# Two dense graph layers on one core: warm-up products, piecewise loads, a redrawn VectorE order, and an end in smaller parts

### What is the reference?

```python
def layer0(x, adj, W, b):
    return adj @ (jnp.einsum('ni,oi->no', x, W) + b)
def layer1(x, adj, W, b):
    deg = adj.sum(axis=1)
    dis = (deg + 1e-8) ** (-0.5)
    return ((dis[:, None] * adj * dis[None, :]) @ x) @ W.T + b
x = _layernorm(x + layer0(x, adj, W0, b0), axis=-1)
x = _layernorm(x + layer1(x, adj, W1, b1), axis=-1)
```

### What was edited?

- Begin: nine products of a constant tile (`gath_lo` filled with ones) run on TensorE ahead of the data. `x` is laid out partition by partition on the host; its first block comes over ScalarE's queue and is rounded by VectorE. Three chunks instead of two come in pieces (`EARLY`), and feature loads are merged.
- VectorE's order in row 0 (degree additions left for later), row 1 (`first`) and row 8 (`features`), with ScalarE's roots and normalisation moved to match.
- End: the last chunk's products are made in four parts of 256 columns; the blocks 0 and 1 get their linear products and their finish before the last part; VectorE writes block 3, and block 2 is stored from ScalarE's queue.

```diff
-EARLY = 2
+EARLY = 3
+WARM = 9
+PART = WIDE // 2
...
# sync queue
-                for q in range(EARLY * JB):
-                    k, j = divmod(q, JB)
-                    sp.dma_start(rows[:, q, :], x_v[k, :, j, :]).then_inc(piece_loaded[q], 16)
-                    sp.dma_start(half(raw, k, j, WIDE), adj_t[0, k, :, j, :]).then_inc(piece_loaded[q], 16)
-                for k in range(EARLY, CH):
-                    sp.dma_start(rows[:, k * JB:(k + 1) * JB, :], x_v[k]).then_inc(x_loaded[k - EARLY], 16)
+                load_piece(0)
+                sp.dma_start(rows[:, 1, :], x[:, 1, :]).then_inc(x_first_loaded[1], 16)
+                load_piece(1)
+                sp.dma_start(rows[:, 2:JB, :], x[:, 2:JB, :]).then_inc(x_loaded[0], 16)
+                load_piece(2)
+                load_piece(3)
+                for k in range(1, CH):
+                    blocks = slice(k * JB, (k + 1) * JB)
+                    sp.dma_start(rows[:, blocks, :], x[:, blocks, :]).then_inc(x_loaded[k], 16)
+                    if k < EARLY:
+                        for q in range(k * JB, (k + 1) * JB):
+                            load_piece(q)
+                        continue
                     if k >= RAW:
                         sp.wait_ge(deg_added, max(k - RAW, 1))
                     load_chunk(0, 0, k)
...
# ScalarE
+                act.dma_start(rows[:, 0, :], x[:, 0, :]).then_inc(x_first_loaded[0], 16)
                 for q in range(EARLY * JB):
                     k, j = divmod(q, JB)
-                    act.wait_ge(piece_loaded[q], 32)
-                    feat = nc.scalar.copy(feat_hi[:, q, :], rows[:, q, :])
-                    adjacency = nc.scalar.copy(half(adj_hi, k, j, WIDE), half(raw, k, j, WIDE))
+                    if q > 0:
+                        if q < 2:
+                            act.wait_ge(x_first_loaded[q], 16)
+                        else:
+                            act.wait_ge(x_loaded[k], 16)
+                        feat = nc.scalar.copy(feat_hi[:, q, :], rows[:, q, :])
+                    act.wait_ge(piece_loaded[q], 16)
+                    if k >= SPLIT and j == 0:
+                        act.wait_ge(hi_used, k - SPLIT + 1)
+                        act.wait_ge(lo_ready, k - SPLIT + 1)
+                    adjacency = nc.scalar.copy(half(adj_hi, k % SPLIT, j, WIDE), half(raw, k, j, WIDE))
...
# VectorE, row()
-                    behind = same(g, 1) or features
+                    behind = features or first
+                    sums, at_moments, at_scales = (2, 3), 4, 5
+                    if first:
+                        sums, at_moments, at_scales = (3, 5), 6, 7
+                    elif features:
+                        sums, at_moments, at_scales = (3, 4), 5, 6
...
                         if k == 0:
                             split_gathered(g - 1)
-                            if degrees and behind:
-                                add_degrees(g - 1, CH - 1)
-                                fold_degrees(g - 1)
-                                turn_degrees(g - 1)
+                        if k == 0 and first:
+                            add_degrees(g - 1, CH - 2)
+                        if k == 1 and behind:
+                            add_degrees(g - 1, CH - 1)
+                            fold_degrees(g - 1)
+                            turn_degrees(g - 1)
...
# VectorE, begin and row 0
+                nc.vector.memset(gath_lo[:, 0:WIDE].bitcast(F32), 1.0).then_inc(warm_ready, 1)
...
+                dve.wait_ge(x_first_loaded[0], 16)
+                nc.vector.tensor_copy(feat_hi[:, 0, :], rows[:, 0, :]).then_inc(first_feat_ready, 1)
...
+                added_with = {3: 2, 5: 3, 6: 4}
                 add_degrees(0, 1)
                 split_x(EARLY)
                 for k in range(EARLY, CH):
                     split_chunk(0, k)
-                    if k > EARLY:
-                        add_degrees(0, k - 1)
+                    if k in added_with:
+                        add_degrees(0, added_with[k])
                     if k < CH - 1:
                         split_x(k + 1)
+                add_degrees(0, CH - 3)
...
# VectorE, the end
+                end_rstd_of(3)
+                end_shift_of(3)
+                dve.wait_ge(end_shift, 4)
+                nc.vector.tensor_scalar(done[:, 3, :], summed[:, 3, :], rstd[:, 3:4], shift[:, 3:4],
+                                        ALU.mult, ALU.add).then_inc(last_done, 1)
...
# TensorE
+                pe.wait_ge(warm_ready, 1)
+                for _ in range(WARM):
+                    nc.tensor.matmul(lin[:, 0:2, :], gath_lo[:, 0:P], gath_lo[:, 0:WIDE], start=True, stop=True)
+                pe.wait_ge(first_feat_ready, 1)
...
-                for h in range(FH):
-                    pe.wait_ge(half_hi_ready, h + 1)
-                    pe.wait_ge(gath_lo_ready, g + h + 1)
-                    for b in range(IB):
+                product_part(0)
+                product_part(1)
+                pe.wait_ge(part_lo_ready, 1)
+                product_part(2)
+                pe.wait_ge(lin_read, IB * g)
+                pe.wait_ge(part_lo_ready, 2)
+                for b in (0, 1):
+                    for h in range(FH):
                         last = linear_half(b, h, 1, last_lin[b])
-                        if h == FH - 1:
-                            last.then_inc(lin_ready, 1)
+                    last.then_inc(lin_ready, 1)
+                product_part(3)
+                pe.wait_ge(part_lo_ready, 3)
+                for b in (2, 3):
+                    linear_half(b, 0, 1, last_lin[b])
+                pe.wait_ge(part_lo_ready, 4)
+                for b in (2, 3):
+                    linear_half(b, 1, 1, last_lin[b]).then_inc(lin_ready, 1)
```

More of the change, by code:

```diff
@@ L41 @@
 DEG_EPS = 1e-8
-EARLY = 2
+EARLY = 3
+WARM = 9
 SQUARE = 32
+PART = WIDE // 2
 QUADS = P // SQUARE
-assert EARLY == SPLIT and CH % RAW == 0 and CH % SPLIT == 0 and IB == JB
+assert SPLIT <= EARLY < RAW and CH % RAW == 0 and CH % SPLIT == 0 and IB == JB
 def same(g, n):
@@ L101, in graph_layers @@
         raw_loaded = [sem(f"raw_loaded{s}") for s in range(RAW)]
-        x_loaded = [sem(f"x_loaded{k}") for k in range(EARLY, CH)]
+        x_loaded = [sem(f"x_loaded{k}") for k in range(CH)]
+        x_first_loaded = [sem(f"x_first_loaded{j}") for j in range(2)]
         piece_loaded = [sem(f"piece_loaded{q}") for q in range(EARLY * JB)]
@@ L113, in graph_layers @@
         feat_lo_ready = sem("feat_lo_ready")
+        warm_ready = sem("warm_ready")
+        first_feat_ready = sem("first_feat_ready")
         piece_hi_ready = sem("piece_hi_ready")
@@ L141, in graph_layers, with part @@
         rows_done = sem("rows_done")
-        half_summed = sem("half_summed")
-        half_hi_ready = sem("half_hi_ready")
+        part_summed = sem("part_summed")
+        part_hi_ready = sem("part_hi_ready")
+        part_lo_ready = sem("part_lo_ready")
         residual_ready = sem("residual_ready")
+        end_summed = sem("end_summed")
+        end_stats = sem("end_stats")
+        end_moments = sem("end_moments")
+        end_root = sem("end_root")
+        end_rstd = sem("end_rstd")
+        end_shift = sem("end_shift")
         block_done = sem("block_done")
+        last_done = sem("last_done")
         last_lin = [lin[:, 0, :], lin[:, 2, :], gathered[:, 0, 0:F], gathered[:, 0, WIDE:WIDE + F]]
+        parts = [(0, 0), (0, 1), (1, 0), (1, 1)]
+        def part(i, h):
+            return slice(h * WIDE + i * PART, h * WIDE + (i + 1) * PART)
         def half(t, s, h, n):
@@ L233, in _ @@
                 store_row(2 * ROWS - 2)
-                for b in range(IB):
+                for b in range(2):
                     sp.wait_ge(block_done, b + 1)
                     sp.dma_start(out_v[ROWS - 1, :, b, :], done[:, b, :]).then_inc(out_stored, 16)
+                sp.wait_ge(last_done, 1)
+                sp.dma_start(out_v[ROWS - 1, :, 3, :], done[:, 3, :]).then_inc(out_stored, 16)
                 sp.wait_ge(out_stored, 16 * (ROWS - 1 + IB))
@@ L276, in roots, with row @@
                                          bias=eps[:, 0:1]).then_inc(root_ready, 1)
-                def row(g, layer):
+                def row(g, layer, first=False):
+                    at_roots, at_normalise = (7, 7) if first else (5, 6)
                     for k in range(CH):
@@ L311, in _ @@
                 act.wait_ge(constants_ready, 1)
-                row(1, 0)
+                row(1, 0, first=True)
                 with act.Fori(2, ROWS) as g:
@@ L318, in _ @@
                         split_gathered(ROWS - 1)
+                    if k == 7:
+                        normalise(ROWS - 1, ROWS - 1, 0)
                     act.wait_ge(rows_done, k + 1)
@@ L337, in _, with split_part @@
                 act.wait_ge(lin_ready, IB * g)
-                for h in range(FH):
[L339 to L353, removed]
+                def split_part(q):
```

(105 more changed lines are left out.)

50 lines of the change are left out of this document (27 added, 23 removed).

### Where does the old version spend its time?

How to read it: one execution, slowest core, us unless ns; L and a number is a source line. 1 busy time by engine, 2 the same in 40 slices (tenths; PEclk the granted TensorE clock), 3 DMA queues, 4 the chain that set the end, 5 groups by cost and what they waited for, 6 DMA issues and landing times.

```text
span 760.6 us, 9344 instructions
## 1 busy us (share of the span) xinstructions
PE 745.7 (98%) x3456; PEld 623.6 (82%) x3456; DVE 557.6 (73%) x591; ACT 324.3 (43%) x292; POOL 0.2 (0%) x4
## 2 busy tenths in 40 slices
PE   6999999999999999999999999999999999999996
PEld 5788888888888888888878888888888888888885
DVE  5999999888898988999899654645546356454544
ACT  5543534425344343533567335343443534434352
POOL 0000000000000000000000000000000000000000
PEclk9999999999999999999999999999999999999999
DMA  8944645544454464444556546455454644646420
GB/s 299 389 182 176 214 131 207 217 167 172 172 203 171 166 221 166 170 162 183 205 216 227 173 162 246 165 199 216 162 197 165 234 179 165 201 189 217 165 84 28
DMA packets 34083, 143.80 MB, mean 189 GB/s; under 512 B 8336, under 2 KB 16528, under 8 KB 17936
## 3 DMA queue, kind: packets, MB, share of 16 engines
q1 hardware_dynamic: 34064, 143.54, 52.9%
HBM read 139.26 MB, written 4.26 MB: 189 GB/s over the span
## 4 chain that ended last, share of the span: by engine, by line
PE 95%; DVE 2%; DMA 1%; SPq 1%; ACT 1%; issue 0%; DVEq 0%
PE gathered L587 89%; PE lin L613 5%; DMA raw<-adj_t 1%; SPq L209 0%; SPq L210 0%; DVE adj_lo L362 0%; DVE deg_acc L375 0%; ACT adj_hi L249 0%; DVE feat_lo L496 0%; DVE summed L564 0%; ACT done L351 0%; DVE deg_acc L381 0%; DVE gath_lo L410 0%; ACT gath_hi L256 0%; DVE stats L569 0%
## 5 line engine op out<-in xcount | busy, mean ns | idle before, releaser
L362 DVE TENSOR_TENSOR adj_lo<-raw,adj_hi 128x2048 fp32r<-128x2048 f32 x126 | 288.3, 2288 | 159.4 <-ACT adj_hi L249 156.9
L587 PE MATMUL gathered<-adj_hi,feat_hi 128*128 128x512 f32 x1024 | 398.0, 390 | 7.0 <-ACT adj_hi L297 6.7
L587 PE MATMUL gathered<-adj_lo,feat_hi 128*128 128x512 f32 x1024 | 397.5, 389 | 0.0
L249 ACT CAST adj_hi<-raw 128x2048 fp32r<-128x2048 f32 x126 | 241.2, 1914 | 350.2 <-PE gathered L587 311.2
L587 PE MATMUL gathered<-adj_hi,feat_lo 128*128 128x512 f32 x1024 | 256.1, 390 | 1.3 <-ACT adj_hi L249 0.7
L587 PEld LDWEIGHTS gathered<-adj_hi,feat_hi 128*128 128x128 f32 x1024 | 192.6, 188 | 47.7 <-ACT adj_hi L297 6.7
L587 PEld LDWEIGHTS gathered<-adj_lo,feat_hi 128*128 128x128 f32 x1024 | 192.5, 188 | 39.9
L587 PEld LDWEIGHTS gathered<-adj_hi,feat_lo 128*128 128x128 f32 x1024 | 191.4, 188 | 41.1 <-ACT adj_hi L249 1.1
L375 DVE TENSOR_TENSOR deg_acc<-deg_acc,raw 128x2048 f32<-128x2048 f32 x48 | 109.7, 2284 | 0.0
L256 ACT CAST gath_hi<-gathered 128x1024 fp32r (+1 forms) x15 | 15.2, 1016 | 58.6 <-PE gathered L587 58.6
L613 PE MATMUL lin<-w_hi,gath_hi 128*128 128x256 f32 x124 | 35.1, 283 | 0.1
(11 more groups left out here) (48 smaller groups left out, 157.4 us busy)
## 6 DMA issues: line engine op xcount, KB each, us to landing
raw<-adj_t SPq DMA_DIRECT2D x126, 1024.0 KB, 4.8
out<-done SPq DMA_DIRECT2D x7, 512.0 KB, 3.7
rows<-x SPq DMA_DIRECT2D x6, 512.0 KB, 9.7
raw<-adj_t SPq DMA_DIRECT2D x8, 256.0 KB, 5.4
rows<-x SPq DMA_DIRECT2D x8, 128.0 KB, 4.5
done<-w_t SPq DMA_DIRECT2D x1, 512.0 KB, 11.6
deg_four<-deg_turned SPq DMA_DIRECT2D x32, 2.0 KB, 1.7
out<-done SPq DMA_DIRECT2D x4, 128.0 KB, 1.7
```

The source lines that it names most:

```text
L249: nc.scalar.copy(adj_hi[:, k % SPLIT, :], raw[:, k % RAW, :]).then_inc(hi_ready, 1)
L362: nc.vector.tensor_tensor(adj_lo[:, k % SPLIT, :], raw[:, k % RAW, :], adj_hi[:, k % SPLIT, :].bitcast(F32), ALU.subtract).then_inc(lo_rea ...
L587: return nc.tensor.matmul(half(gathered, parity, h, WIDE), half(feat, k * JB + j, h, P), half(adjacency, k % SPLIT, j, WIDE), start=start, ...
```

### How long did it take before?

| | before |
|---|---|
| median of 3 runs | 762.32 us (761.93 to 763.9) |
| the profiled execution | 762.56 us, span 760.6 us |
| TensorE (PE) busy | 745.7 us, 98% of the span |
| VectorE (DVE) busy | 557.6 us, 73% |
| ScalarE (ACT) busy | 324.3 us, 43% |
| DMA | 143.80 MB, 189 GB/s over the span |
| chain that ended last | PE 95%, DVE 2%, DMA 1%, SPq 1%, ACT 1% |

### What happened to the run time?

Run time stayed within half a per cent, up by 0.24%.

The changed kernel takes 764.71 us (median of 22 runs, 763.51 to 766.4) against 762.91 us before: the ratio is 1.0024, with a 95% interval of 1.0019 to 1.003. The forecast was 758.2 us.

The account below looks back on a forecast made before the run. TensorE was taken to bound the kernel, so only begin, change of layers and tail could give time: 1.7 + 0.8 + 1.7 = 4.2 us, 0.55%, leading to 758.2 us, between 756.7 and 760.2, with chance 0.82 of faster by over 0.3%.

Parts of the forecast that it names:

- and for VectorE's queue behind it: At the begin, an early TensorE waits for chunk 3's load and then VectorE's queue; the begin counts 1.7 us, not 2.9 us.
- The sum of gains: Begin, row 8 and end together: 1.7 + 0.8 + 1.7 = 4.2 us, 0.55%.
- The begin, forecast 1.7 us: Start of the kernel: 0.9 + 1.3 + 0.7 = 2.9 us possible, counted as 1.7 us because loads limit it.
- the constant products: At the begin, running constant products first saves the slow start of three pairs, 3 x 0.44 = 1.3 us.
- the first product: At the begin, two first loads side by side, rounded on two engines, bring it about 0.9 us earlier.
- the loads would limit the rest: At the begin, chunk 3 kept ScalarE waiting until 21.99 us, and the bytes ahead of it are the same.
- Row 8, forecast 0.8 us: At the change of layers, a 0.6 us wait goes: 0.8 us with the slow start after it.
- the wait for the scaled features goes with the degree work moved one chunk later: In row 8, moving the degree work removes TensorE's wait of 0.6 us for the scaled features.
- The end, forecast 1.7 us: Finishing two blocks during the last part leaves about half of a 6.1 us chain; some 0.6 us is given back.
- The strongest way to the other side: Chunk 3 stays late, VectorE's deferred additions delay later chunks, row 8 trades waits; only the end's 1.5 us remains: 760.8 us.

### Why was the prediction wrong?

The main cause: the redrawn order of VectorE, above all the degree additions put off from row 0 into row 1, costs more than the begin and the end win. With the begin and the end of the change but VectorE's order as before, the kernel took 760.37 us, 2.6 us under the kernel before. With the additions put off as well (and row 8 redrawn, which alone changed nothing) it took 764.46 us, 1.5 us over it; with everything, 764.71 us, 1.8 us over it. The order is worth 4.4 us by the medians, 3.4 us by the spans of the traces.

The step that failed: the prediction let VectorE's order cost at most a part of the begin's gain, which it cut from 2.9 to 1.7 us because TensorE would wait for a late load "and for VectorE's queue behind it", and it gave the order no cost of its own; the runs show 4.4 us. The sum of gains, 4.2 us, was off by less: begin and end together gave 2.6 us, and 3.9 us with a row 8 that forms its scales earlier. (From 762.32 us the sum leads to 758.1 us, not 758.2 us, which changes nothing.)

Point by point:

- **The begin, forecast 1.7 us: right for the begin alone.** Alone it gave 2.05 us by the medians, 1.4 us by the spans of the traces; in the changed kernel 0.85 us is left at the end of row 0. Its parts were less exact: the constant products were put at 1.3 us and brought 0.6 us (761.12 us with, 761.69 us without them), 0.9 us by the traces; the first product was to come 0.9 us earlier and came 0.6 us earlier. That the loads would limit the rest was right, though not for the reason given, the bytes ahead of chunk 3, which was rounded from 20.74 us instead of 21.99 us: the load of chunk 4 waits for a buffer that VectorE's first degree addition frees, and with three chunks in pieces that addition came after the twelfth, so that loads fell to 101 GB/s between 21 and 24 us (408 GB/s before).
- **Row 8, forecast 0.8 us: wrong.** Alone it gave nothing (763.24 us, ratio 1.0). The step "the wait for the scaled features goes with the degree work moved one chunk later" was true of that wait, but the same edit moved the scales of the last layer-0 row behind the split of chunk 6; ScalarE's normalisation then waited 3.39 us for them with row 8 redrawn alone (3.26 us in the changed kernel), and TensorE waited at chunk 7. With the scales put ahead of that split, on top of the begin and the end, the kernel took 759.08 us instead of 760.37 us; by the traces 1.0 us of that lies in row 8.
- **The end, forecast 1.7 us: right in kind, 1.2 us in size.** The prediction halved a closing chain of 6.1 us and gave back 0.6 us for narrower products and one more wait; that makes 2.45 us, and it counted 1.7 us without a reason. From the end of row 14's linear products to the point where the closing chain passes from TensorE to VectorE it took 756.35 - 714.91 = 41.4 us against 753.09 - 712.75 = 40.3 us before, so 1.1 us were given back and not 0.6 us; the chain behind it shrank by 2.2 us. The count came nearer than its own working would have, which is luck.
- **The missing term: rows 0 and 1.** The prediction asked whether the additions would hold up the chunks after chunk 3, and not what they do to the next row. Three of row 0's eight additions, where the kernel before has one, come after the last chunk split of row 0 in VectorE's queue, the last of them behind row 1's second split, and with them the refills for row 1 and the degrees of row 0. With all but that last one back in their places, and all else of the change, the time is 761.78 us, 3.2 us better. Row 1's order was moved later to suit, which puts ScalarE's normalisation ahead of the rounding of row 2's first chunk; with the additions late as well, the product split of row 1 came 2.2 us too late for TensorE, and still 1.36 us too late with the additions back. Taking that split ahead of the degrees in row 2, with the degrees one chunk later and no other edit to the change, gave 762.42 us.
- **The two do not add up simply.** By the medians row 1's new order without the postponed additions costs 1.1 us, the postponed additions without row 1's new order 4.1 us, both together 4.4 us (by the traced spans 1.6, 4.2 and 3.4 us; the last addition is late and row 8 redrawn in all three). With row 1's old order the wait of 2.2 us at row 2 became waits of 1.72 and 0.87 us within row 1, where VectorE itself stood still for 1.80 us until the late degrees came back from memory. In these runs the lateness was paid at whichever product needed the queue first.
- **"The strongest way to the other side" named the mechanism and stopped too early.** Deferred additions holding up later chunks was what happened, but it was priced as a gain withheld (760.8 us) and not as a new wait, 2.2 us long, in the next row. Some executions then pay again: after that wait the granted clock stood at 0.50, the lower level of 1.2 GHz, from 108 to 111 us in one execution, and the 24 linear products took 4.60 us, where another took 3.11 us at 1.00. Of the 22 executions of the changed kernel, the five with a mean granted clock of 1.000 took 763.51 to 764.26 us, the eight with 0.997 or less 765.38 to 766.4 us. The spread of 2.9 us by itself does not show this: the kernel before has 2.6 us (761.93 to 764.52 us).

What stays open: why the clock falls after the wait in some executions and not in others. A wait of 2.2 us at this place stands in three traces, two of the changed kernel and one with the first addition moved; the clock fell in one of them, and the order in time is all that ties it to the wait. How much of the difference between the medians (1.8 us) and the traces (1.1 us) is the clock was not measured.

### What carries over to other kernels?

Before counting a gain at one end of the busiest engine's chain, add up the queues of the engines that feed it over the next stages: work postponed on a queue that is nearly full (VectorE was busy 29.88 of 30 us between 60 and 90 us before the change) is not free; here it came back as a wait where the queue's last result was needed. An operation that frees a load buffer belongs as early as its data allow; moving one addition four pieces forward was worth 0.6 us in the best kernel (0.7 us by the traces) and 1.9 us in the changed one (1.2 us by the traces). The version with the begin, the end, early scales in row 8 and that early addition takes 758.44 us, ratio 0.9936 to the kernel before, and beats both kernels.

### What did the hardware show that was not expected?

- A wait of TensorE can cost more than its length: after 2.2 us of standing still, one execution shows the granted clock at 0.50 for three of the stretches of 1 us that follow, and another shows 1.00 throughout. The Trainium skill, "TensorE: Matmul & The Clock Gate", section Part 1: The HAM clock gate, names the same two levels, 1.2 and 2.4 GHz, with the lower one for an idle array; the trace with 0.50 agrees on the level, the other stayed at the higher one after the same wait.
- At the begin of the kernel before, pairs of products started 8.59 - 7.74 = 0.85 us apart while the granted clock was shown as 1.00, and 11.83 - 11.38 = 0.45 us apart a few us later. The products' spacing showed the slow start; the clock column did not. The last line below is a stretch of 1 us: its length, TensorE's busy us with the count, the granted clock, the share of the DMA engines and GB/s.

```profile
8.59 1.06 PE L587 MATMUL gathered<-adj_lo,feat_hi 128*128 128x512 f32 x2
...
11.83 0.61 PE L587 MATMUL gathered<-adj_lo,feat_hi 128*128 128x512 f32 x2
```

```profile
8.00:9.00 1.00, 1.00 (x3) 1.00 1.04 373
```

- A product of 256 columns started every 0.120 us (2.87 us for 24), more than half of the 0.227 us for 512 columns (43.55 us for 192), so the last chunk in parts of 256 columns takes 48 x 0.120 - 24 x 0.227 = 0.3 us longer by this estimate; in the trace its 48 products took 4.31 + 1.46 = 5.77 us, against 24 x 0.227 = 5.45 us.
